# Attention in 16 unrolled steps, with the exponentials on ScalarE out of PSUM, and row transfers split at partition 112

### What is the reference?

```python
h = tok_ref(x, tok_W, tok_b, cls_token)          # patches @ W + b, class token in front
h = concatenate([h, txt], axis=1)                # 16 x 114 x 256
h = h + attn_ref(layernorm(h), Wqkv, bqkv, Wproj, bproj)
h = h + moe_ref(layernorm(h), W1, b1, W2, b2, Wr, br)
h = h + token_stat_attn_ref(layernorm(h), qkv_w, temp, out_w, out_b)
h = h + gated_ref(layernorm(h), weight, bias, ...)

def attn_ref(x, Wqkv, bqkv, Wproj, bproj):       # 16 heads, hd = 16
    q, k, v = split(x @ Wqkv + bqkv)             # each to B, heads, T, hd
    att = einsum('bhtd,bhsd->bhts', q, k) / sqrt(hd)
    att = softmax(where(causal, att, -inf), axis=-1)
    y = (att @ v).transpose(0, 2, 1, 3).reshape(B, T, C)
    return y @ Wproj + bproj
```

### Which lines change?

The attention loop becomes 16 unrolled steps on every engine, reading q and k/v of each group in place; the GpSimd copies go. The factor of the scores moves into q. VectorE makes the negated row maximum and copies the transposed probabilities; the subtraction goes; ScalarE takes four exponentials of 114 columns, one per head, straight from the scores' bank with the maximum as bias. Scores of step n+1 are issued at the head of step n, and wait for the exponentials of step n. Transposes of v, of the probabilities and of y, and the projection, take banks 4 and 5 in turn. Transfers of 114 rows are split in 112 and 2; the load of h is also halved by groups.

```diff
+        def by_rows(eng, dst, src, signal):
+            for at in (slice(0, T // 16 * 16), slice(T // 16 * 16, T)):
+                eng.dma_start(dst[at], src[at]).then_inc(signal, 16)
...
                     for g in range(1, G):
                         sp.dma_start(PT[:, g], patches[g]).then_inc(patches_loaded[g - 1], 16)
                         if g == 1:
-                            sp.dma_start(H[:], h_base).then_inc(h_loaded, 16)
+                            by_rows(sp, H[:, 0:2 * GB, :], h_base[:, 0:2 * GB, :], h_loaded[0])
+                    by_rows(sp, H[:, 2 * GB:, :], h_base[:, 2 * GB:, :], h_loaded[1])
...
-                    dve.wait_ge(h_loaded, 16)
                     for g in range(G):
+                        if g % 2 == 0:
+                            dve.wait_ge(h_loaded[g // 2], 32)
...
-                                              BQP[:, n:n + 1], None, ALU.add).then_inc(q_made, 1)
+                                              BQP[:, n:n + 1], HD ** -0.5, ALU.add, ALU.mult).then_inc(q_made, 1)
...
                 @block.scalar
-                    def exp_scores(g, q, b):
-                        act.wait_ge(s_shifted, g * 16 + 4 * q + b + 1)
-                        act.activation(PR[:, q % 2, b, :], PR[:, q % 2, b, :], ACT.Exp, scale=HD ** -0.5).then_inc(p_ready, 1)
+                    def exp_scores(n, b):
+                        act.wait_ge(max_made, GB * n + b + 1)
+                        if n >= 2:
+                            act.wait_ge(t_in_psum, place["p", n - 2, b] + 1)
+                        for h in range(HQ):
+                            ins = act.activation(PR[:, n % 2, b, h * T:h * T + T], bank[b][0:T, h * T:h * T + T], ACT.Exp, bias=MX[:, n % 2, b, h:h + 1])
+                        ins.then_inc(p_ready, 1)
...
+                    for n in range(N):
+                        g, q = divmod(n, NQ)
+                        exp_next(n, 0)
+                        if n:
+                            move_y(n - 1)
+                        exp_next(n, 1)
+                        if q == 1 and g:
                             move_normed(g - 1)
+                        exp_next(n, 2)
+                        if g + 1 < G:
+                            move_v(g + 1, q)
+                        exp_next(n, 3)
...
                 @block.vector
-                    def shift_scores(g, q, b):
...
+                    def row_max(n, b):
+                        dve.wait_ge(s_in_psum, GB * n + b + 1)
+                        if n >= 2:
+                            dve.wait_ge(p_ready, GB * (n - 2) + b + 1)
+                        dve.tensor_reduce(MX[:, n % 2, b, :], bank[b][0:T, 0:GT].rearrange("p (h s) -> p h s", h=HQ), AX.X, ALU.max, negate=True).then_inc(max_made, 1)
+
+                    def move_probs(n, b):
+                        dve.wait_ge(t_in_psum, place["p", n, b] + 1)
+                        dve.tensor_copy(PTR[:, n % 2, b, :], t_bank("p", n, b)[0:T, 0:GT]).then_inc(t_by_vector, 1)
...
+                    for n in range(N):
+                        g, q = divmod(n, NQ)
+                        if q == 2 and g:
+                            add_to_h(g - 1)
+                        for b in range(GB):
+                            if n + 1 < N:
+                                row_max(n + 1, b)
+                            move_probs(n, b)
+                        if n:
+                            norm_y(n - 1)
...
                 @block.tensor
+                    def scores(n):
+                        g, q = divmod(n, NQ)
                         for b in range(GB):
-                            if q or not isinstance(g, int):
-                                pe.wait_ge(s_shifted, g * 16 + 4 * q - 3 + b)
+                            if n:
+                                pe.wait_ge(p_ready, GB * (n - 1) + b + 1)
                             pe.matmul(bank[b][0:T, 0:GT], IB[0:T, 0:T], MK[:, :], start=True, stop=False, skip_group_check=True)
...
+                    for n in range(N):
+                        g, q = divmod(n, NQ)
+                        if n + 1 < N:
+                            scores(n + 1)
+                        transpose_probs(n, 0)
+                        transpose_probs(n, 1)
+                        if n:
+                            apply_probs(n - 1)
+                        if q == 1 and g:
+                            transpose_y(g - 1)
+                        transpose_probs(n, 2)
+                        if g + 1 < G:
+                            transpose_v(g + 1, q)
+                        if n:
+                            y_rows(n - 1)
+                        transpose_probs(n, 3)
+                        if q == 1 and g:
+                            project(g - 1)
...
-                        sp.dma_start(h_rows[0:B * T, :].rearrange("(b t) c -> t b c", t=T), H[:]).then_inc(rows_stored, 16)
+                        by_rows(sp, h_rows[0:B * T, :].rearrange("(b t) c -> t b c", t=T), H, rows_stored)
...
-                        sp.dma_start(x_rows[0:B * T, :].rearrange("(b t) c -> t b c", t=T), XG[:]).then_inc(rows_stored, 16)
+                        by_rows(sp, x_rows[0:B * T, :].rearrange("(b t) c -> t b c", t=T), XG, rows_stored)
...
-                            sp.dma_start(H[:, g * GB:g * GB + GB, :], h_rows[g * GT:g * GT + GT, :].rearrange("(b t) c -> t b c", t=T)).then_inc(h_back[g], 16)
+                            by_rows(sp, H[:, g * GB:g * GB + GB, :], h_rows[g * GT:g * GT + GT, :].rearrange("(b t) c -> t b c", t=T), h_back[g])
...
-                            sp.dma_start(out[bass.ds(i * 2 + s, 1)].rearrange("b t c -> t (b c)"), OO[:, s, :]).then_inc(stored[s], 16)
+                            by_rows(sp, out[bass.ds(i * 2 + s, 1)].rearrange("b t c -> t (b c)"), OO[:, s, :], stored[s])
```

More of the change, by code:

```diff
@@ L87, in early_fusion @@
         tssa_loaded = sem("tssa_loaded")
-        h_loaded = sem("h_loaded")
+        h_loaded = [sem(f"h_loaded{i}") for i in range(2)]
         consts_loaded = sem("consts_loaded")
@@ L313, in early_fusion @@
             YNT = psb("y_normed_T", [128, KT, GT])
-            vT_in_psum, v_ready = sem("vT_psum"), sem("v_ready")
-            s_in_psum, s_shifted, max_made, p_ready = sem("s_psum"), sem("s_shifted"), sem("max_made"), sem("p_ready")
-            pT_in_psum, pT_ready = sem("pT_psum"), sem("pT")
+            s_in_psum, max_made, p_ready = sem("s_psum"), sem("max_made"), sem("p_ready")
+            t_in_psum, t_by_scalar, t_by_vector = sem("t_psum"), sem("t_by_scalar"), sem("t_by_vector")
             y_in_psum, yT_ready, yrow_in_psum, y_normed, rd_made = (sem(n) for n in ("y_psum", "yT", "yrow_psum", "y_normed", "rd_made"))
-            ynT_in_psum, ynT_ready, proj_in_psum, h_added, st_made = (sem(n) for n in ("ynT_psum", "ynT", "proj_psum", "h_added", "a_stats_made"))
@@ L320, in groups @@
[L320 to L324, removed]
-            with nc.Block() as block:
[L327 to L335, removed]
+            h_added, st_made = sem("h_added"), sem("a_stats_made")
@@ new lines, in early_fusion, with uses_of_step @@
+            N = G * NQ
+            def uses_of_step(n):
+                g, q = divmod(n, NQ)
+                uses = [("p", n, 0), ("p", n, 1)]
+                if q == 1 and g:
+                    uses += [("ynT", g - 1, k) for k in range(KT)]
+                uses.append(("p", n, 2))
+                if g + 1 < G:
+                    uses.append(("v", g + 1, q))
+                uses.append(("p", n, 3))
+                if q == 1 and g:
+                    uses += [("proj", g - 1, j) for j in range(2)]
+                return uses
@@ new lines, in early_fusion, with t_bank @@
+            use = [("v", 0, q) for q in range(NQ)]
+            for n in range(N):
+                use += uses_of_step(n)
+            use += [("ynT", G - 1, k) for k in range(KT)] + [("proj", G - 1, j) for j in range(2)]
+            place = {u: i for i, u in enumerate(use)}
+            moved = {}
+            for kinds in (("p",), ("v", "ynT")):
+                for i, u in enumerate([u for u in use if u[0] in kinds]):
+                    moved[u] = i + 1
+            def t_bank(*u):
+                return bank[4 + place[u] % 2]
@@ new lines, in move_v, with move_y @@
+                    def move_v(g, q):
+                        act.wait_ge(t_in_psum, place["v", g, q] + 1)
+                        act.activation(VS[:, g % 2, HQ * q:HQ * q + HQ, :, 0:HD],
+                                       t_bank("v", g, q)[0:T, :].rearrange("p (h b d) -> p h b d", h=HQ, b=GB)[:, :, :, HD:2 * HD],
+                                       ACT.Copy).then_inc(t_by_scalar, 1)
+                    def move_y(n):
+                        act.wait_ge(y_in_psum, n + 1)
+                        act.activation(YT[:, n % 2, :], bank[6][:, 0:GT], ACT.Copy).then_inc(yT_ready, 1)
@@ L352, in move_normed @@
                     def move_normed(g):
                         for k in range(KT):
```

(175 more changed lines are left out.)

44 lines of the change are left out of this document (9 added, 35 removed).

### What does the profiler show before the change?

One profiled execution on the slowest core, in us unless ns is written; L12 is line 12 of the kernel. 1 busy time (PEld: TensorE's weight loads), 2 busy tenths in 40 slices (PEclk: granted clock), 3 DMA queues, 4 the chain that ended last, 5 costly groups with the idle time before them and its releaser, 6 DMA issues. The chain is left out here.

```text
span 805.0 us, 15452 instructions
## 1 busy us (share of the span) xinstructions
PE 637.6 (79%) x4550; PEld 491.9 (61%) x4551; DVE 387.2 (48%) x1087; ACT 377.6 (47%) x904; POOL 224.3 (28%) x259
## 2 busy tenths in 40 slices
PE   6569897878775513999999999989359677898895
PEld 4454365756554512988999899889335455554452
DVE  0266665757675393111111122111173487489994
ACT  0024455555653242665666566456143544455552
POOL 0014010010000012334344344323240624145654
PEclk8779969899999555999999999999778597777655
DMA  7220000000001571145224521542210000000000
GB/s 204 88 83 2 1 1 2 2 1 0 0 0 46 209 235 33 27 146 146 40 38 145 144 40 33 147 135 38 63 56 1 0 1 0 2 12 17 20 21 24
DMA packets 25327, 44.32 MB, mean 55 GB/s; under 512 B 4643, under 2 KB 20731, under 8 KB 23132
## 3 DMA queue, kind: packets, MB, share of 16 engines
q1 hardware_dynamic: 18718, 34.72, 12.9%
q0 software_dynamic: 6576, 9.19, 6.9%
HBM read 33.51 MB, written 10.38 MB: 55 GB/s over the span
## 5 line engine op out<-in xcount | busy, mean ns | idle before, releaser
L947 PE MATMUL bank<-gathered_T,w 128*128 128x128 f32 x1056 | 127.9, 280 | 9.1 <-issue 8.0
L947 PEld LDWEIGHTS bank<-gathered_T,w 128*128 128x128 f32 x1056 | 126.0, 196 | 13.4 <-issue 10.0
L956 PE MATMUL bank<-w,hidden 128*128 128x256 f32 x528 | 125.0, 380 | 0.0
L895 ACT ACTIVATE hidden<-bank,b 128x128 f32<-128x128 f32 x264 | 95.0, 368 | 27.9 <-PE bank L947 11.8
L956 PEld LDWEIGHTS bank<-w,hidden 128*128 128x128 f32 x528 | 95.2, 190 | 10.3
L920 DVE TENSOR_TENSOR expert_out<-bank,b 128x256 f32<-128x256 f32 x33 | 14.0, 425 | 152.8 <-PE bank L956 113.7
L856 POOL DMA_INDIRECT h_rows<-weighted,scatter_tokens x34 | 54.3, 1598 | 38.1 <-DVE weighted L922 37.1
L382 DVE TENSOR_REDUCE row_max<-bank 114x4 f32<-114x456 f32 x64 | 39.9, 624 | 27.9 <-PE bank L437 27.9
L895 ACT ACT_TABLE_LOAD x33 | 42.3, 1283 | 21.9 <-issue 19.6
L341 ACT ACTIVATE probs<-probs 114x456 f32<-114x456 f32 x64 | 37.4, 584 | 22.2 <-DVE probs L386 22.0
L463 PE MATMUL bank<-identity,probs 114*114 114x114 f32 x256 | 37.7, 289 | 8.6 <-ACT probs_T L346 8.6
(11 more groups left out here) (226 smaller groups left out, 1134.3 us busy)
## 6 DMA issues: line engine op xcount, KB each, us to landing
w<-in_w SPq DMA_DIRECT2D x16, 1024.0 KB, 7.2
patches_T<-in_patches SPq DMA_DIRECT2D x3, 768.0 KB, 23.3
x_rows<-moe_rows SPq DMA_DIRECT2D x1, 1881.0 KB
h<-in_h_base SPq DMA_DIRECT2D x1, 1824.0 KB
h_rows<-h SPq DMA_DIRECT2D x1, 1824.0 KB
h<-h_rows SPq DMA_DIRECT2D x4, 456.0 KB
out<-out_tile SPq DMA_DIRECT2D x16, 114.0 KB
b<-in_b SPq DMA_DIRECT2D x8, 128.0 KB, 7.6
```

Source lines behind the costliest of these rows:

```text
L895: act.activation(HB[:, i, :], bank[i % 4][:, at:at + 128], ACT.Gelu, bias=B1[:, s, i:i + 1]).then_inc(hid_ready, 1)
L947: mm = pe.matmul(bank[i % 4][:, at:at + 128], W1[:, s, k, i * 128:i * 128 + 128], GXT[:, k, :], start=k == 0, stop=k == KT - 1)
L956: mm = pe.matmul(bank[5][:, 0:C], HB[:, i, :], W2[:, s, i, :], start=i == 0, stop=i == HT - 1)
```

### How fast was the old version?

| | |
|---|---|
| median of 3 runs | 811.56 us (804.7 to 813.23) |
| profiled execution | 807.46 us, span 805.0 us |
| TensorE matmul busy | 637.6 us (79%) |
| weight load busy | 491.9 us (61%) |
| VectorE busy | 387.2 us (48%) |
| ScalarE busy | 377.6 us (47%) |
| GpSimd busy | 224.3 us (28%) |
| DMA | 44.32 MB, mean 55 GB/s |

### What did the forecast say?

The prediction took embedding as bound by the load of h and attention as unchanged, with ScalarE in series with TensorE. It summed 811.6 - 8 (embedding) - 3 (reading h back) to about 800 us, range 784 to 813.

### Did it help?

New time over old: 0.9732, so faster.

The changed kernel took 788.28 us in the median of 10 runs (785.19 to 793.33), the kernel before 812.76 us in 10 (804.7 to 819.67). The ratio is 0.9732, 95% interval 0.9689 to 0.9775: 2.7% faster. The profiled execution of after has a span of 786.1 us, 18.9 us under the profiled one of before, which at 807.46 us lay 5 us under its kernel's median.

What follows compares the result with a forecast made beforehand.

Steps and rivals of the forecast that it cites:

- Embedding: Load of h bounds this stage; halved and split, the last 48 matmuls follow at once: about 8 us less, all on the path.
- Attention: Attention loop: stays where it is, within 10 us either way; new cycle estimated at 8.1 us against 7.9 us a quarter.
- the deeper overlap: Attention loop: buys little, because ScalarE is now in series with TensorE, scores having to wait for the exponentials.
- the projection: Attention, once per group: projection and residual add delay the cycle, as they do in the kernel before.
- Reading h back: Queue needs 6.74 us to issue four transfers before the next stage; spread evenly, about 3 us less.
- the last output store: Stores lie under routing work; the last output store gives at most 1 us.
- The way to the other side: Attention: exponential out of PSUM costs 0.36 us, not 0.30, or issues late; some 20 us more, 820 us; slower given 0.13.

### Why was the prediction right, and where it was wrong?

The forecast was 800 us (784 to 813); the kernel took 788.28 us against 812.76. Direction and range held; the centre was 12 us too high, from two terms. For attention the forecast said no change, within 10 us either way, and the measured change was 10.6: that the range of the total held is owed to its width and not to that term.

**The main cause.** Two waits went. In embedding TensorE no longer waits for the load of h: the stage ended at 37.5 us instead of 50.0. In attention the next group's scores no longer wait until a group is drained: the stage took 143.8 us instead of 154.4. With the transfers changed alone, and attention untouched, the kernel took 794.16 us against 812.06, so about 18 us of the 24.5 by the medians. By the two traces the transfers give 12.6 + 3.3 us and attention 10.6; the other stages, the router and those behind it, took 8 us more in the profiled run of after. The profile with the transfers alone shows the same: router 26.1 us against 23.4 before, slot lists and experts 301.4 against 299.3, the rest 225.0 against 221.0. So it is no effect of the new attention. The router took 26.1 us in all seven other profiles, also in the one with all transfers of 114 rows whole, with TensorE's granted clock at 0.50 to 0.55 there and 0.64 in the one profile of before; why is not shown. How the gain divides is known only to within some 5 us, since the medians' intervals are that wide.

**Embedding: right mechanism, term too small.** The forecast took 8 us for the wait. It was 8.75 us, and it went. The other 4 us are matmuls: before, the last 72 matmuls were busy 8.37 + 13.51 = 21.88 us, after 17.51. The windows view (from and to, length, PE busy and count, weight loads, VectorE, ScalarE, GpSimd, granted clock, DMA share, GB/s) shows two things the forecast did not price. Before:

```profile
15.00:20.00 5.00, 4.26 (x10) 3.47 (x11) 0.00 (x0) 0.00 (x0) 0.00 (x0) 0.50 0.90 196
...
24.00:28.00 4.00, 0.11 (x1) 0.00 (x0) 0.00 (x0) 0.00 (x0) 0.00 (x0) 1.00 0.36 153
...
32.00:36.00 4.00, 3.14 (x8) 2.54 (x9) 3.84 (x11) 0.00 (x0) 0.00 (x0) 0.50 0.04 17
```

After:

```profile
16.00:20.00 4.00, 3.70 (x10) 2.97 (x11) 0.00 (x0) 0.00 (x0) 0.00 (x0) 0.59 0.98 265
20.00:24.00 4.00, 4.00 (x20) 3.44 (x19) 3.08 (x9) 0.00 (x0) 0.00 (x0) 0.98 1.04 295
...
28.00:32.00 4.00, 4.00 (x20) 3.51 (x20) 2.48 (x7) 0.00 (x0) 0.00 (x0) 1.00 0.04 10
```

After its pause of 8.75 us TensorE went on at a granted clock of 0.50, the level of 1.2 GHz, and the 48 matmuls behind it took 13.51 us. Without that pause the clock, which had been low at the start of these matmuls here too (0.59 from 16 to 20 us), was at 1.00, 2.4 GHz, from about 20 us on. With h in two halves of whole transfers the same 48 matmuls followed a pause of 1.50 us at 1.00 and took 10.60 us. So the wait cost about 2.9 us once more in the matmuls behind it. The other 1.5 of the 4.4 us lie in the 24 matmuls ahead of the pause, which took 8.37 us before and 5.45 to 7.1 us in other runs, by where the clock rose; they are not the wait's. Profiles that share after's embedding ended it at 33.8 to 37.5 us.

From 24 to 28 us, while h was still landing, the DMA share was 0.36 before; with the rows split at 112 it was 1.04 from 20 to 24 us. The Trainium skill, "DMA: Bandwidth & Descriptors", section "Why a DMA increments its semaphore by 16 and not by 1", says that a transfer is spread over the largest number of engines up to 16 that divides the outermost size of both its sides, which for 114 rows is 6 of 16 or 0.375: the trace agrees with its 0.36. Spreading was not the only way, though: with h loaded in two halves of whole 114-row transfers embedding ended at 39.1 us, and with one load split at 112 at 39.7 us. What mattered is that the first groups' rows come by about the time that TensorE needs the banks: it still waited 1.50 and 2.92 us in these two runs, instead of 8.75.

**Attention: the step that failed.** The forecast said that attention stays where it is, because scores now wait for the exponentials and the deeper overlap buys little; it took 10.6 us less. Half of the reason held. ScalarE is in the cycle: with one exponential per image in place of four, and all else kept, a step fell from 7.1 to 6.0 us and the kernel took 773.05 us. But the terms were too large: estimated 4.75 (exponentials), 0.9 (other copies), 0.6 (first maximum) and 1.8 us (mask, scores, signals), 8.1 in all; in the trace the exponentials and copies took 5.01 us together, the first maximum 0.67 and mask, scores and signals 1.46, which makes 7.1.

What the forecast missed is the boundary between groups. It judged attention by one ordinary quarter of 7.9 us and passed over the quarter that ends a group, in which the kernel before wrote no scores until all its transposes and products were done. Its timeline, from the first maximum of a group's last quarter to the first of the next group:

```profile
162.81 0.63 DVE L382 TENSOR_REDUCE row_max<-bank 114x4 f32<-114x456 f32 x1 [2.13 <-PE bank L437]
...
172.89 1.00 PE L474 MATMUL bank<-probs_T,v_rows 114*32 114x114 f32 x32 [0.20 <-ACT probs_T L346]
...
173.82 0.98 PE L433 MATMUL bank<-mask,identity_bf 114*114 114x456 bf16 x4
...
175.81 0.63 DVE L382 TENSOR_REDUCE row_max<-bank 114x4 f32<-114x456 f32 x1 [2.37 <-PE bank L437]
```

That quarter took 13.0 us, the other two such ones 11.8 and 11.9. The kernel after, from a group's last maxima to the next group's and across a step with the projection:

```profile
113.50 0.63 DVE L406 TENSOR_REDUCE neg_row_max<-bank 114x4 f32<-114x456 f32 x1 [1.86 <-PE bank L471]
...
120.65 0.63 DVE L406 TENSOR_REDUCE neg_row_max<-bank 114x4 f32<-114x456 f32 x1 [1.85 <-PE bank L471]
...
134.95 0.63 DVE L406 TENSOR_REDUCE neg_row_max<-bank 114x4 f32<-114x456 f32 x1 [1.85 <-PE bank L471]
...
146.31 0.61 DVE L406 TENSOR_REDUCE neg_row_max<-bank 114x4 f32<-114x456 f32 x1
```

Its three boundaries took 7.2, 6.9 and 6.9 us, 15.7 us less in sum. The forecast had the projection delay attention as it did before, but that step became longer: 146.31 - 134.95 = 11.4 us, where the kernel before took 9.0 to 10.1 us, and three of them give 5.6 us back. All other steps together took 67.4 us against 66.8 before: there the forecast of no change held.

Two runs show that the boundary's gain is the order's doing and not the new division of work. With the new order but the old division (VectorE subtracts, ScalarE takes one exponential of 456 columns and does the copies) attention took 138.2 us and the kernel 781.03 us. With the new division but the next group's scores last at the three boundaries, as they were (VectorE and ScalarE in the order this needs), it took 159.8 us and 798.59 us. So the new loop with the old division is worth 16.2 us, putting the scores back at the boundaries alone loses 16.0 (1.6 of it ahead of the first boundary, at a lower clock), and moving the subtraction into ScalarE's bias gave 5.6 back. What else came with the new loop, unrolling and reading q and k/v in place, has little left to it if the parts add up: with the boundaries put back attention is 5.4 us above before, about what the division costs. Each is read from one profile; attention of one and the same code differed by up to 3.4 us between profiles.

**Reading h back: right.** The forecast was 3 us less, since the queue would issue the spread transfers faster; measured 7.3 us before and 4.0 us after, from the issue to the first statistics. With the transfers whole again the queue needed 6.59 us for its four issues, with the split 2.99 us for eight. The at most 1 us forecast for the last output store can't be told apart: the stage behind reading back took 221.0 us before, 223.9 after, and 221.4 to 226.4 in runs that share after's code there.

**The way to the other side** did not come. The forecast's case for a slower kernel, 820 us, was an exponential out of PSUM at 0.36 us instead of 0.30; four in a row took 1.10 us, 0.27 each. One lasted 387 ns in the mean, but in a row they overlap. The Trainium skill, "ScalarE: Activation LUTs", section "What ACT_TABLE_LOAD costs", gives an activation with a bias per partition 280 ns and 0.833 ns per column, with an overlap of 93 ns in a row. From that page I estimate 375 ns for 114 columns by itself and 1.22 us for four; the trace's 387 ns mean agrees, and its 1.10 us for four is less.

### What carries over to other kernels?

Read the boundary of a loop apart from its ordinary step: there the next iteration's first work may start only when everything is drained, and starting it ahead was worth 16.0 us here, where the shift of work between engines cost 5.6. Before moving an operation to another engine, see on which cycle it will lie: here subtraction on VectorE ran beside ScalarE, while four short exponentials lay between one set of scores and the next. A first transfer that many later steps wait for should be cut so that its first part comes first, and so that its outermost size spreads over the DMA engines.

### What did the runs show of the hardware?

- A pause of 8.75 us was followed by matmuls at a granted clock of 0.50, and 48 of them took 13.51 us; behind a pause of 1.50 us they ran at 1.00 and took 10.60 us. The wait's price was about 11.7 us in all, 2.9 of them in slower matmuls.
- Eight transfers in split form were issued in 2.99 us, where four whole ones held the queue for 6.59 to 6.74 us: twice the number was issued in less than half the time. The last two of the four whole ones took 5.86 of the 6.74 us.
- Four exponentials of 114 columns out of PSUM took 1.10 us, one of 456 columns 0.64 us: the three extra starts cost 0.46 us an image, or 1.8 us a step, of which the step gave back 1.1 when they went.
